# A routed mixture-of-experts layer: the last unit's tokens go through all experts, the other units get a fixed block per expert

## The chip, the core and the metric

One core of a Trainium2 chip runs the whole layer. The metric is the time of one execution on the device in microseconds (us); a profile of one more execution shows what each engine did. The engines are PE (matrix products, "PEld" its weight loads), DVE (VectorE), ACT (ScalarE), POOL (GpSimd) and SP, which here only issues transfers.

## The reference

`x` is 4 sequences of 1024 tokens with 64 features. Three layers follow each other (`ln` is a layer norm without scale):

```python
q, k, v = x @ Wq + bq, x @ Wk + bk, x @ Wv + bv
y = einsum(d_gamma * einsum(q, k), v) @ Wo + bo           # attention without softmax, decayed by a 1024 x 1024 table
h = where(y >= 0, y, a * y)
n = ln(h)                                                  # state space layer, 128 channels, scanned over the tokens
A = exp(-softplus(n @ Wd + bd)); u = (1 - A) * B * (n @ Wx + bx)
h = h + (C * scan(A, u)) @ Wy + by
n = ln(h)                                                  # 16 experts, hidden size 128, the best 2 of each token
probs = softmax(n @ gate_w + gate_b); the top 2, renormalised to sum 1 -> dispatch[token, expert]
h = h + sum_e dispatch[:, e] * ((silu(n @ w1[e]) * (n @ w2[e])) @ w3[e])
```

The reference computes all 16 experts for every token and weighs 14 of them with zero.

## The kernel before

The tokens are cut into four units: two pairs of sequences, each in two halves of 512 tokens, so a unit is 1024 tokens, 8 tiles of 128 rows. Attention, layer norms and the scan run unit after unit. The program of each engine is written out along a list of beats: `BEAT` says how many beats after the end of a unit's attention (`unit_end`) each step of it is due, with a second number for the last unit, and `due(name, m)` gives the units whose step falls in beat m. An engine works through its list strictly in order, with waits on semaphores.

The experts are routed. For each unit the two best experts of each token are found on DVE (`choose_marks`, `choose_one`), `count` ranks the tokens of each expert on PE, and `place` and `give_slots` turn this into a slot for each token and choice. Experts get whole blocks of 128 slots, 32 blocks a unit (`BLOCKS`); which expert owns a block is known only at run time (`spread`, `owner_rows`, `owners`). POOL then scatters the normed rows into a buffer in DRAM, one indirect transfer for each of 8 tiles and 2 choices (`scatter`), 16 a unit; each row goes with its rest for a product in two halves (`rows_high`, `rows_low`, 512 bytes).

Four blocks are a group, 8 groups a unit, 32 in all. A group passes four pieces (`expert_piece`): load of slots by SP (`load_slots`), transposes on PE (`turn_slots`) and a copy on ACT (`take_slots`); first products with w1 and w2 of the owner, a high and a low half of the weights, as fp32r (`hidden`); `silus` on ACT and `gated` on DVE; transposes of the activations (`turn_act`, `take_act`); second products (`result`), a copy by DVE (`take_result`) and a store to DRAM from ACT's queue (`store_results`). `FFN_RATES` says how many pieces fall in each beat from `FFN_BEAT` on, while the last unit's layers are still running; the rest follows behind the beats. When the eight groups of a unit are stored, POOL gathers the rows back with 16 indirect transfers (`gather`), in the order of `POOL_ORDER`; behind the last group DVE weighs and adds them (`combine`), and SP stores the output.

SP also fills the four slot buffers with zeros (8 transfers of 1 MB) and loads w1 and w2 in four parts through a stage in `xs`; ACT and POOL split each part into halves (`w12_high`, `w12_low`), on ACT in beats 14, 15, 31 and 36.

Of the kernel before, what the change touches and what calls it, by code (L numbers as in the profile page):

```python
# [6 lines left out]
F32R = mybir.dt.float32r  # L7
# [5 lines left out]
PE_ENGINE = mybir.EngineType.PE  # L13

P = 128
# [13 lines left out]
BLOCKS = 2 * UT + NE  # L29
GB = 4  # L30
GROUPS = BLOCKS // GB
ALL_GROUPS = UNITS * GROUPS
# [13 lines left out]
    "relu": (0, 0), "sq1": (2, 3), "std1": (2, 4), "tanh_table": (9, 6), "turned": (8, 5), "tanh": (11, 7),  # L46
    "keep": (11, 7), "half": (26, 21), "sqrt_table": (11, 15), "sq2": (17, 14), "std2": (18, 14), "high": (23, 15),
    "h": (22, 16), "center1": (3, 3), "turn": (6, 6), "d": (7, 7), "x": (9, 8), "b": (10, 9), "c": (13, 11),
    "out": (15, 13), "center2": (17, 14), "turn_h": (21, 15), "count": (24, 17), "owner_row": (31, 21),
# [3 lines left out]
    "place": (24, 17), "slots": (25, 17), "spread": (26, 17), "owners": (32, 22), "weights": (30, 27),  # L53
}
MIX_LAG = 1
# [5 lines left out]
W12_HIGH_BEATS = (14, 15, 31, 36)  # L61
# [14 lines left out]
def due(name, m):  # L76

    return [u for u in range(UNITS) if m - unit_end(u) == BEAT[name][u == UNITS - 1]]
# [12 lines left out]

def build_layer(nc, xT, dgT, wqk, vecs, wssm, wgate, rows, wvo, wy, w12, w3, out):
    with ExitStack() as ctx:
# [5 lines left out]

        slots_dram = [nc.dram_tensor(f"slots{r}", [BLOCKS * P, 2 * D], F32).ap() for r in range(UNITS)]  # L100
        results_dram = [nc.dram_tensor(f"results{r}", [BLOCKS * P, D], F32).ap() for r in range(UNITS)]
# [10 lines left out]
        n2 = sb("n2", [P, UT, D])  # L112
# [9 lines left out]
        ffn_rows = sb("ffn_rows", [P, 2, UT, 2 * D])  # L122
# [12 lines left out]
        w12_hi = sb("w12_hi", [P, NE * 2 * HID], F32R)  # L135
        w12_lo = sb("w12_lo", [P, NE * 2 * HID], F32R)
        w3_sb = sb("w3_sb", [P, NE * D])
        w12_stage = xs
# [12 lines left out]
        block_at = sb("block_at", [P, 1])  # L151
# [10 lines left out]
        r_b = sb("r_b", [P, UT])  # L162
# [4 lines left out]
        slot_i = sb("slot_i", [P, UNITS, 2, UT], I32)  # L167
        is_past = sb("is_past", [BLOCKS, NE])
        owner_col = sb("owner_col", [BLOCKS, 1])
        owner_i = sb("owner_i", [1, UNITS * BLOCKS], I32)  # L170
# [5 lines left out]
        slots = sb("slots", [P, SLOT_BUFS, GB, 2 * D])  # L176
        slots_t = sb("slots_t", [P, 2, GB, P], F32R)
        act_t = sb("act_t", [P, 2, GB, P])
        res = sb("res", [P, 2, GB, D])

        dead_kq = kq[:, 0].rearrange("p k t -> p (k t)")
        act = dead_kq[:, 0:2 * GB * HID].rearrange("p (s n c) -> p s n c", s=2, c=HID)
        silu = dead_kq[:, 2 * GB * P:4 * GB * P].rearrange("p (s n c) -> p s n c", s=2, c=HID)

        back_v = dg[:, 0].rearrange("p j t -> p (j t)").rearrange("p (u i k d) -> p u i k d", u=UNITS, k=2, d=D)
# [8 lines left out]
        ld_w12 = [sem(f"ld_w12_{i}") for i in range(4)]  # L194
# [25 lines left out]
        h2_done, h_done, hi_done, rows_done = sem("h2_done"), sem("h_done"), sem("hi_done"), sem("rows_done")  # L220
# [5 lines left out]
        w12_hi_done, w12_lo_done = sem("w12_hi_done"), sem("w12_lo_done")  # L226
        scattered = [sem(f"scattered{i}") for i in range(UNITS)]
# [3 lines left out]
        aturned, ain_done = sem("aturned"), sem("ain_done")  # L231
        res_done, res_read = sem("res_done"), sem("res_read")
        stored = [sem("stored0"), sem("stored1")]
        gathered = [sem(f"gathered{i}") for i in range(UNITS * COMBINES)]
# [12 lines left out]
        def rows_b(b):  # L247
            return slice(b * D, (b + 1) * D)

# [17 lines left out]


        def rows_low(eng, u):
            eng.wait_ge(hi_done, u + 1)  # L270
            eng.tensor_tensor(ffn_rows[:, u % 2, :, D:2 * D].bitcast(F32R), n2[:, :, :], ffn_rows[:, u % 2, :, 0:D],
                              ALU.subtract).then_inc(rows_done, 1)

        @block.sync
        def _(sp):
# [24 lines left out]
            for jj in range(4):  # L300
                load_dg(1, jj)

            def load_w12(i):
                for r in (0, D):
                    sp.dma_start(w12_stage[r:r + D, i % 2, :], w12[:, i * 1024:(i + 1) * 1024]).then_inc(ld_w12[i], 16)  # L305

            sp.wait_ge(v_proj, 4)
            sp.wait_ge(kq_proj, 8)
            load_w12(0)
            load_w12(1)  # L310

            sp.wait_ge(consts, 1)
            for r in range(UNITS):
# [4 lines left out]
            for i in range(2, 4):  # L318
                sp.wait_ge(w12_lo_done, i - 1)
                load_w12(i)  # L320
# [795 lines left out]
```

## Time and profile before

| | us |
|---|---|
| median of the runs (368.43 to 374.3) | 373.26 |
| the profiled execution | 373.72 |
| its span, first to last instruction | 372.0 |
| PE busy in it | 241.1 |
| DVE, ACT, POOL busy | 158.6, 113.3, 141.9 |

The span is what the profile's rows cover; some us lie around it. Busy times of engines overlap, and a busy PE need not run at its full clock: the profile gives the clock that was granted, 1.00 being full. A row of the timeline has start and duration in us, the engine and line, what it does, how often, and in brackets the idle time before it with what ended it.

### The profile page before, as it was taken

Reading aid. Unit: us, or ns where it says so; the run is one execution under the profiler, and the core shown is the slowest. Engines: PE = TensorE matmul, PEld = TensorE weight load, DVE = VectorE, ACT = ScalarE, POOL = GpSimd, SP = SyncE. Lnnn points to the kernel's source line nnn. Section 1 sums busy time; section 2 is a strip of 40 time slices with the busy share of each in tenths; the row PEclk is TensorE's granted clock in tenths of the full one; section 3 lists DMA queues with packets and bytes.
Section 4 is the critical chain, followed back from the end, with each engine's and each line's share of the span. In section 5 each row is a group of like instructions: output and inputs, shape, how many; then the busy total and the mean of one; then the engine's idle time right before and its main releaser. Section 6 shows DMA issues by size and latency. Waiting matters only on the chain.

```text
span 372.0 us, 4409 instructions
## 1 busy us (share of the span) xinstructions
PE 241.1 (65%) x1400; PEld 159.4 (43%) x1400; DVE 158.6 (43%) x291; ACT 113.3 (30%) x183; POOL 141.9 (38%) x158
## 2 busy tenths in 40 slices
PE   8999999879939844994296065189822994353000
PEld 7432333322412333774296065089722994253000
DVE  1545768799668805782372011014201331025411
ACT  2212461470235107832351122035301552020000
POOL 4001300338732760167307727700672007701770
PEclk9999999899978975899589558559955899556555
DMA  7906999001140122151233223234413442213410
GB/s 215 380 28 179 381 348 257 23 0 42 52 134 7 58 78 58 28 137 62 71 83 102 82 75 71 54 90 127 117 27 84 100 101 39 41 21 78 92 40 18
DMA packets 55061, 37.01 MB, mean 99 GB/s; under 512 B 24896, under 2 KB 49664, under 8 KB 55040
## 3 DMA queue, kind: packets, MB, share of 16 engines
q1 hardware_dynamic: 34048, 26.23, 23.3%
q0 software_dynamic: 4096, 6.30, 6.3%
q10 hardware_dynamic: 16896, 4.20, 5.5%
q8 instruction: 13, 0.21, 0.2%
q14 instruction: 8, 0.07, 0.1%
HBM read 18.89 MB, written 17.83 MB: 99 GB/s over the span
## 4 chain that ended last, share of the span: by engine, by line
PE 31%; another core or an unknown queue 25%; issue 13%; DVE 11%; SPq 7%; POOL 4%; DMA 4%; ACT 3%; ACTq 0%; POOLq 0%; DVEq 0%
PE ring L741 6%; PE acc L761 5%; SPq L316 5%; PE ring L610 4%; POOL dg L400 4%; PE acc L624 3%; PE ring L750 3%; DMA xs<-w 2%; DVE mixed L858 2%; PE ring L724 2%; DVE state L899 2%; PE ring L567 2%; PE side L583 2%; SPq L305 1%
## 5 line engine op out<-in xcount | busy, mean ns | idle before, releaser
L400 POOL DMA_INDIRECT dg<-results,slot_i x64 | 61.0, 953 | 85.8 <-issue 85.8
L390 POOL DMA_INDIRECT slots<-ffn_rows,slot_i x64 | 63.8, 997 | 52.6 <-DVE slot_i L956 34.4
L741 PE MATMUL ring<-w_hi,slots_t 128*128 x128 | 41.5, 348 | 30.3 <-issue 21.6
L980 DVE TENSOR_TENSOR kq<-ring,kq 128x512 f32<-128x512 f32 x32 | 22.1, 690 | 80.3 <-ACT kq L492 49.8
L761 PE MATMUL acc<-w_sb,act_t 128*128 x256 | 38.4, 301 | 15.0 <-DVE res L986 9.4
L858 DVE TENSOR_TENSOR mixed<-ring,dg 128x1024 f32<-128x1024 f32 x32 | 39.0, 1219 | 14.2 <-PE ring L610 14.2
L741 PEld LDWEIGHTS ring<-w_hi,slots_t 128*128 128x128 f32 x128 | 28.7, 224 | 36.4 <-issue 34.9
L761 PEld LDWEIGHTS acc<-w_sb,act_t 128*128 128x128 f32 x256 | 36.9, 222 | 17.1 <-issue 17.0
L741 PE MATMUL ring<-w_lo,slots_t 128*128 x128 | 37.8, 317 | 0.0
L624 PE MATMUL acc<-mixed,v 128*64 128x512 f32 x128 | 35.4, 632 | 3.7 <-ACT nT L427 2.2
L610 PE MATMUL ring<-kq 64*128 64x512 f32 x128 | 37.5, 663 | 0.0
L485 ACT ACTIVATE slots_t<-ring 128x512 fp32r<-128x512 f32 x32 | 19.1, 597 | 54.8 <-remote 37.0
L986 DVE COPY res<-acc 128x256 f32<-128x256 f32 x32 | 13.5, 423 | 49.9 <-remote 39.7
L492 ACT ACTIVATE kq<-ring 128x512 f32<-128x512 f32 x32 | 19.1, 598 | 46.2 <-remote 25.9
L724 PE MATMUL ring<-ident,slots 128*128 128x128 f32 x128 | 22.5, 305 | 15.9 <-issue 9.1
L382 POOL TENSOR_TENSOR w_lo<-xs,w_hi 128x1024 fp32r<-128x1024 f32 x4 | 9.4, 2368 | 60.8 <-ACT w_hi L479 60.8
L741 PEld LDWEIGHTS ring<-w_lo,slots_t 128*128 128x128 f32 x128 | 28.9, 226 | 0.0
L750 PE MATMUL ring<-ident,kq 128*128 128x128 f32 x128 | 22.7, 307 | 7.0 <-ACT act_t L498 4.8
L498 ACT ACTIVATE act_t<-ring 128x512 f32<-128x512 f32 x32 | 19.0, 594 | 23.0 <-remote 20.3
L724 PEld LDWEIGHTS ring<-ident,slots 128*128 128x128 f32 x128 | 17.1, 169 | 18.7 <-issue 18.6
L750 PEld LDWEIGHTS ring<-ident,kq 128*128 128x128 f32 x128 | 17.1, 161 | 8.7 <-issue 8.7
L650 PE MATMUL side<-nT,wssm_sb 64*128 64x512 f32 x64 | 18.0, 641 | 2.1 <-DVE drive L884 1.7
(129 smaller groups left out, 265.2 us busy)
## 6 DMA issues: line engine op xcount, KB each, us to landing
slots<-zeros SPq DMA_DIRECT2D x8, 1024.0 KB, 11.0
slots<-slots SPq DMA_DIRECT2D x32, 256.0 KB
dg<-dgT SPq DMA_DIRECT2D x8, 512.0 KB, 8.0
results<-res ACTq DMA_DIRECT2D x32, 128.0 KB
xs<-w SPq DMA_DIRECT2D x8, 256.0 KB, 6.6
xs<-xT SPq DMA_DIRECT2D x4, 256.0 KB, 6.6
slots<-ffn_rows,slot_i POOLq DMA_INDIRECT x64
dg<-results,slot_i POOLq DMA_INDIRECT x64
```

Of the source, the lines that this page charges most:

```text
L390: pool.indirect_dma_start(out=slots_dram[r], out_offset=bass.IndirectOffsetOnAxis(ap=slot_i[:, r, k, i:i + 1], axis=0), in_=ffn_rows[:, r ...
L400: pool.indirect_dma_start(out=back_v[:, r, i, k, :], out_offset=None, in_=results_dram[r], in_offset=bass.IndirectOffsetOnAxis(ap=slot_i[: ...
L485: s.activation(slots_t[:, n % 2].rearrange("p n c -> p (n c)"), ring[:, 0, :], ACT.Copy).then_inc(sin_done, 1)
L492: s.activation(silu[:, n % 2], h1, ACT.Silu).then_inc(silu_done, 1)
L610: mm = pe.matmul(ring[:, 2 * (step % 2) + b, :], kq[rows_b(b), hh, 0, j * P:(j + 1) * P], kq[rows_b(b), hh, 1, th * CW:(th + 1) * CW], sta ...
L624: mm = pe.matmul(acc[rows_b(b), :], v[:, u // 2, j, b, :], mixed[:, step % 2, b, :], start=j == 0, stop=j == JT - 1)
L724: mm = pe.transpose(ring[:, 0, k * P:(k + 1) * P], slots[:, n % SLOT_BUFS, k, :], ident[:, :])
L741: mm = pe.matmul(ring[:, 2 + k // 2, k % 2 * 2 * HID:(k % 2 + 1) * 2 * HID], slots_t[:, n % 2, k, :], w[:, bass.ds(experts[n][k] * (2 * HI ...
L750: mm = pe.transpose(ring[:, 1, k * P:(k + 1) * P], act[:, n % 2, k, :], ident[:, :])
L761: mm = pe.matmul(acc[:, k * D:(k + 1) * D], act_t[:, n % 2, k, :], w3_sb[:, bass.ds(experts[n][k] * D, D)], start=True, stop=True)
L858: dve.tensor_tensor(mixed[:, step % 2], ring[:, r:r + 2, :], dg[:, u % 2, j, :].unsqueeze(1).broadcast_to([P, BH, CW]), ALU.mult).then_inc ...
L980: dve.tensor_tensor(act[:, n % 2], both[:, :, HID:2 * HID], silu[:, n % 2], ALU.mult).then_inc(act_done, 1)
```

## The change

- The last unit isn't routed. Its normed rows are transposed (`turn_x`), its 16 dispatch weights for each token are formed (`dispatches`), transposed, stored to DRAM and spread over 64 partitions for each expert (`store_given`, `spread_given`, 4 MB in SBUF). Then 32 dense groups follow, 16 experts on two column halves of 256 tokens per sequence: first products with w1 from the rows and with w2 from the weighed rows (`weigh`, DVE), silu and product as before, second products that add up over the experts in one bank (`result_dense`). At the end DVE adds the residual, PE transposes, ACT copies (`end_sum`, `turn_sum`, `take_sum`). No scatter, gather, count or slots for this unit.
- The other three units keep 8 groups each, 24 in all. Each expert has one block of its own, whose weights lie in SBUF; what exceeds 128 tokens goes into 16 shared blocks, for which SP loads the weights of the owner, four loads a group (`load_weights`).
- First products are plain fp32, two blocks on the two row halves (64 partitions each), and come out transposed, so that the activations feed the second products directly. Rows are 256 bytes, slots are transposed in pairs (two transposes a group), the hidden halves alternate between two pairs of banks.
- Results are copied by ACT and stored from SP's queue. The halves of w1 and w2 with their stage and copies go; the zero fill is 3 transfers of 1 MB.
- `BEAT`, `FFN_BEAT`, `FFN_RATES` and the places of `combine` have new values.

The core of the diff:

```diff
-FFN_BEAT = 65
+FFN_BEAT = 66
-FFN_RATES = (2, 2, 2, 2, 2, 2, 2, 1, 2, 3, 1, 2, 2, 1, 3, 3, 4, 4, 7, 6, 3, 1, 3, 1)
-POOL_ORDER = ("s0", "s1", "s2", "s3", "g0", "g1", "g2", "g3")
+FFN_RATES = (2, 2, 0, 1, 2, 2, 5, 4, 3, 4, 1, 4, 3, 2, 4, 4, 2, 4, 3, 4, 4, 4, 5, 2)
+POOL_ORDER = ("s0", "s1", "s2", "g0", "g1", "g2")
+COMBINE_AFTER = (29, 31, 40, 47, 49, 53)
...
-                for k in range(GB):
-                    mm = pe.transpose(ring[:, 0, k * P:(k + 1) * P], slots[:, n % SLOT_BUFS, k, :], ident[:, :])
+                for q in range(PAIRS):
+                    mm = pe.transpose(slots_bank[:, q * P:(q + 1) * P],
+                                      slots[:, n % SLOT_BUFS, 2 * q:2 * q + 2, :].rearrange("p n d -> p (n d)"), ident[:, :])
...
-                for k in range(GB):
-                    for part, w in enumerate((w12_hi, w12_lo)):
-                        mm = pe.matmul(ring[:, 2 + k // 2, k % 2 * 2 * HID:(k % 2 + 1) * 2 * HID], slots_t[:, n % 2, k, :],
-                                       w[:, bass.ds(experts[n][k] * (2 * HID), 2 * HID)], start=part == 0, stop=part == 1)
+                for part in range(2):
+                    c = (part * PAIRS + q) * P
+                    for b in range(2):
+                        if g < OWN_GROUPS:
+                            w = w12_sb[rows_b(b), own_expert(g * GB + 2 * q + b)]
+                        else:
+                            w = w12_shared[rows_b(b), k % WEIGHT_BUFS, q]
+                        mm = pe.matmul(hidden_banks(n)[:, b, c:c + P], w[:, part * HID:(part + 1) * HID],
+                                       slots_t[rows_b(b), n % 2, q, :], start=True, stop=True)
...
+            def hidden_dense(n):
+                c, e = divmod(n - ROUTED, NE)
+                if c == 0:
+                    pe.wait_ge(weighed_done, e + 1)
+                pe.wait_ge(act_done, n - 1)
+                cols = slice(c * PAIRS * P, (c + 1) * PAIRS * P)
+                for part in range(2):
+                    for b in range(BH):
+                        x = weighed[rows_b(b), e, cols] if part else nT2[rows_b(b), cols]
+                        mm = pe.matmul(hidden_banks(n)[:, b, part * PAIRS * P:(part + 1) * PAIRS * P],
+                                       w12_sb[rows_b(b), e, part * HID:(part + 1) * HID], x, start=True, stop=True)
+                mm.then_inc(hid_done, 1)
+            def result_dense(n):
...
+                for b in range(BH):
+                    mm = pe.matmul(sum_bank(c)[rows_b(b), :], w3_sb[:, e * D:(e + 1) * D], act[:, n % ACT_BUFS, b, :],
+                                   start=e == 0, stop=e == NE - 1)
...
+            for n in range(ROUTED):
+                r, g = divmod(n, GROUPS)
+                behind = RES_LAG + 1 if g == 0 and r in LATE_PARTS else STORE_LAG
+                while n_stored <= n - behind:
+                    store_results(n_stored)
+                    n_stored += 1
                 load_slots(n)
+                if 1 <= g <= SHARED_GROUPS:
+                    load_weights(r, g - 1)
+                if n == GIVEN_AT:
+                    store_given()
+            for i, n in enumerate(range(n_stored, ROUTED)):
+                if i < GIVEN_LOADS:
+                    spread_given(i)
+                store_results(n)
```

## Rows read from the trace of the kernel before

**Rows 1.** The page: PE's busy time, then its clock in 40 slices (tenths).
```profile
PE 241.1 (65%) x1400; PEld 159.4 (43%) x1400; DVE 158.6 (43%) x291; ACT 113.3 (30%) x183; POOL 141.9 (38%) x158
...
PEclk9999999899978975899589558559955899556555
```
**Rows 2.** Windows: length, busy time and count by engine, granted clock, DMA share, GB/s.
```profile
31.00:66.00 35.00, 32.09 (x142) 10.80 (x138) 24.13 (x23) 14.53 (x20) 5.86 (x3) 1.00 1.02 314
66.00:128.00 62.00, 51.73 (x230) 18.37 (x230) 50.74 (x93) 21.39 (x33) 30.61 (x28) 0.92 0.14 43
...
221.70:262.30 40.60, 26.93 (x191) 25.43 (x190) 8.50 (x18) 12.95 (x24) 15.17 (x16) 0.73 0.35 86
262.30:306.20 43.90, 28.63 (x207) 26.74 (x207) 9.73 (x18) 14.60 (x27) 15.12 (x16) 0.77 0.36 86
```
**Rows 3.** Timeline of PE between two series, two neighbouring groups.
```profile
301.52 1.00 PE L761 MATMUL acc<-w_sb,act_t 128*128 x8
302.36 0.61 PE L724 MATMUL ring<-ident,slots 128*128 128x128 f32 x4
...
303.92 0.60 PE L750 MATMUL ring<-ident,kq 128*128 128x128 f32 x4
304.36 1.00 PE L761 MATMUL acc<-w_sb,act_t 128*128 x8
```
**Rows 4.** Timeline of POOL: s2's first transfer, g3's first and last.
```profile
159.46 0.98 POOL L390 DMA_INDIRECT slots<-ffn_rows,slot_i  x1 [4.27 <-DVE slot_i L956]
...
342.36 1.14 POOL L400 DMA_INDIRECT dg<-results,slot_i  x1 [16.46 <-issue]
...
361.58 0.94 POOL L400 DMA_INDIRECT dg<-results,slot_i  x1 [0.30 <-issue]
```
**Rows 5.** Windows between and inside series, columns as in rows 2.
```profile
242.00:262.00 20.00, 18.66 (x131) 17.93 (x132) 6.08 (x13) 9.67 (x18) 0.00 (x0) 0.79 0.43 109
...
228.00:242.00 14.00, 1.67 (x9) 1.17 (x9) 0.87 (x2) 1.19 (x2) 10.39 (x11) 0.57 0.19 46
269.00:286.00 17.00, 3.49 (x16) 2.69 (x14) 0.74 (x2) 1.54 (x3) 9.96 (x11) 0.55 0.22 46
```
**Rows 6.** Timeline within g2: PE's transposes and ACT's steps.
```profile
309.81 0.60 ACT L485 ACTIVATE slots_t<-ring 128x512 fp32r<-128x512 f32 x1 [1.73 <-issue]
...
310.92 0.61 PE L724 MATMUL ring<-ident,slots 128*128 128x128 f32 x4
...
314.83 0.60 ACT L492 ACTIVATE kq<-ring 128x512 f32<-128x512 f32 x1 [4.42 <-remote]
...
329.04 0.60 ACT L485 ACTIVATE slots_t<-ring 128x512 fp32r<-128x512 f32 x1 [9.33 <-remote]
```
**Rows 7.** Timeline of PE: the first product after the stop in s2.
```profile
184.04 1.12 PE L696 MATMUL side<-ident,hT 128*128 128x128 f32 x4 [12.50 <-DVE n L878]
```
**Rows 8.** Timeline of DVE: the last step of the kernel.
```profile
365.27 0.42 DVE L1001 TENSOR_TENSOR h<-h,dg 128x256 f32<-128x256 f32 x1
```
**Rows 9.** Chain that ended last: start, us, records of three shapes.
```profile
20.21 1.06 PE ring L610 x4
21.27 1.01 PE acc L624 x4
...
69.78 1.10 PE turn L637 x8
```
**Rows 10.** Timeline: ACT's wait for staged w12, PE's first products behind it.
```profile
63.69 1.06 ACT L479 ACTIVATE w_hi<-xs 128x1024 fp32r<-128x1024 f32 x1 [11.11 <-DMA xs<-w]
...
66.05 1.98 PE L624 MATMUL acc<-mixed,v 128*64 128x512 f32 x4 [1.49 <-ACT nT L427]
```
**Rows 11.** Groups by line: busy, mean ns of one, idle before.
```profile
L980 DVE TENSOR_TENSOR kq<-ring,kq 128x512 f32<-128x512 f32 x32 | 22.1, 690 | 80.3 <-ACT kq L492 49.8 <-issue 30.5
```
**Rows 12.** Timeline of SP's queue: four weight loads in a row.
```profile
29.73 2.39 SPq L305 DMA_DIRECT2D xs<-w  x4
```
**Rows 13.** Timeline of ACT at the end of s0.
```profile
105.87 0.60 ACT L436 ACTIVATE squares<-turn 128x512 f32<-128x512 f32 x1 [8.52 <-remote]
```

More of the change, by code:

```diff
@@ L76, in due @@
 def due(name, m):
-    return [u for u in range(UNITS) if m - unit_end(u) == BEAT[name][u == UNITS - 1]]
+    return [u for u in range(UNITS) if m - unit_end(u) == BEAT[name][u == LAST] and not (u == LAST and name in ROUTING)]
 def expert_pieces_at(m):
@@ L89, with out_order @@
 EARLY_PIECES = sum(len(expert_pieces_at(m)) for m in range(BEATS))
+def out_order():
+    order = []
+    routed = [("routed", r, m) for r in range(PARTS) for m in range(COMBINES)]
+    for n in range(ALL_GROUPS + 1):
+        if n + RES_LAG - 1 in END_AT:
+            order.append(("dense", LAST, END_AT.index(n + RES_LAG - 1)))
+        order += [part for part, after in zip(routed, COMBINE_AFTER) if after == n]
+    return order
+OUT_ORDER = out_order()
 def build_layer(nc, xT, dgT, wqk, vecs, wssm, wgate, rows, wvo, wy, w12, w3, out):
@@ L348, in _ @@
+            done = 0
+            for kind, r, m in OUT_ORDER:
+                if kind == "routed":
+                    done += 1
+                    sp.wait_ge(combined, done)
+                else:
+                    sp.wait_ge(summed, m + 1)
+                for b in range(BH):
+                    out_tiles(r, m * LAST_TILES, LAST_TILES, b)
+            sp.wait_ge(out_done, 16 * BH * len(OUT_ORDER))
         @block.gpsimd
@@ L526, in _ @@
                     take_kq(1, PROJ1_BEATS[m])
-                for u in due("high", m):
-                    rows_high(u)
                 for u in due("h", m):
@@ L765, in expert_piece, with turn_sum @@
+            def turn_sum(c):
+                pe.wait_ge(sum_done, c + 1)
+                if c == 0:
+                    pe.wait_ge(given_done, 1)
+                for t in range(PAIRS):
+                    mm = pe.transpose(side[:, c, t * P:(t + 1) * P], sum_t[:, c, t * P:(t + 1) * P], ident[:, :])
+                mm.then_inc(sum_turned, 1)
             def expert_piece(n, piece):
-                if piece == 0 and n < ALL_GROUPS:
+                if piece == 0 and n < ROUTED:
                     turn_slots(n)
-                if piece == 1 and 1 <= n <= ALL_GROUPS:
-                    hidden(n - 1)
@@ L770, in expert_piece @@
-                if piece == 2 and 2 <= n <= ALL_GROUPS + 1:
-                    turn_act(n - 2)
-                if piece == 3 and n >= 3:
-                    result(n - 3)
+                if piece == 1 and 1 <= n <= ROUTED:
+                    for q in range(PAIRS):
+                        hidden(n - 1, q)
+                if piece == 1 and ROUTED < n <= ALL_GROUPS:
+                    hidden_dense(n - 1)
+                if piece == 2 and n >= RES_LAG:
+                    (result if n < ROUTED + RES_LAG else result_dense)(n - RES_LAG)
@@ L775, in _ @@
+                if piece == 3 and n in TURN_AT:
+                    turn_sum(TURN_AT.index(n))
             pe.wait_ge(consts_pool, 2)
@@ L828, in _ @@
                     expert_piece(n, piece)
-            for piece_no in range(EARLY_PIECES, (ALL_GROUPS + 3) * PIECES):
+            for piece_no in range(EARLY_PIECES, (ALL_GROUPS + RES_LAG) * PIECES):
                 expert_piece(*divmod(piece_no, PIECES))
```

435 lines of the change are left out of this document (262 added, 173 removed), and 3 rows, old and new, of the table BEAT.

## Prediction

> **What bounds the kernel now.** I read the page's busy line and its clock line first [rows 1]. PE is busy for 241 of 372 us. The clock line stands at full level for the first third; from there on it falls and rises several times. The first 128 us are attention, with PE nearly full; the expert groups come after, so the question is what stops PE there.
>
> Next I cut the span into stages, the expert stage at the starts of POOL's series of gathers [rows 2]. Each of the first two of these stretches holds eight groups, and takes 40.6 and 43.9 us, while PE has 27 to 29 us of work in it. Undisturbed groups follow each other every 2.84 us: two neighbouring result products start at 301.52 and 304.36 [rows 3]. Eight of these are 22.7 us, so 17.9 and 21.2 us of each stretch are lost.
>
> The POOL timeline says where. POOL issues eight series of 16 indirect DMAs, four scatters (s0 to s3) and four gathers (g0 to g3), some 20 us each; s2 begins at 159.46, g0 at 221.7 (where I cut the stages), g3 runs from 342.36 to 362.5 [rows 4]. Windows laid inside and between the series [rows 5] show PE busy for 18.66 of 20 us where POOL is idle, and for 1.67 of 14 and 3.49 of 17 us in the later part of g0 and g1. The timeline of g2 [rows 6] shows the form of it: PE's transposes are recorded at 310.92, yet ScalarE, which only waits for them, takes them at 329.04; its silu comes 5 us after its copy of slots. So while a series runs, from 5 to 12 us after its start, what PE hands to ScalarE and VectorE comes 5 to 18 us late. What does this I can't see in the trace; I take its price from the rows. After s2 PE waits 12.5 us in one piece [rows 7].
>
> The end is g3: the last group is done at 339, then come a whole gather, the last sums (end 365.7, [rows 8]) and the output, up to 372.0. The profiled run took 373.72 us, 1.7 more than its span; the median of the runs shown is 373.26, so the two can be taken as one.
>
> **The change, part by part.** *Fewer series.* s3 and g3 go. g3 lies bare in the tail. s3's loss and a part's worth of groups go with it. Six series stay, in the order s0, s1, s2, g0, g1, g2. Their instructions are the same in number and kind, so I give them the same length.
>
> *Before s2.* The staged w12 halves go, with ScalarE's and POOL's copies of them. ScalarE waited 11.1 us for one load at 63.69, and unit 2's first products started 1.5 us late and at the lower clock (1.98 us for four records instead of the 1.01 of [rows 9]) [rows 10]; with the next four records I count 3 us off. On the other side s2 now becomes due after 25 instead of 17 expert pieces (four pieces are one group): 6.25 groups for 4.25. The zero fill falls from 8 MB to 3 MB; nothing else waited for it, so that is nothing.
>
> *A routed group.* Before: four transposes of slots, eight first products, four transposes of the activations (0.44 us to the next product), eight records of second products (0.84): 2.84 [rows 3]. After: two transposes, first products as 16 records of 64 rows by 128 columns, the same eight records of second products, no transposes of activations. The first products aren't in the trace. Lower end: four 64-row records of 512 columns take 1.06 us [rows 9]; they stream as many columns in all as the 16 records here, so 1.06. Upper end: eight 128-row records of 128 columns take 1.10 us [rows 9], so 16 without overlap of the halves take 2.2. The row halves plainly overlap in the first row (0.27 us a record at four times the columns), so I take a value near it, 1.3. Two transposes are half of 0.44. Group: 0.25 + 1.3 + 0.85 = 2.4 us; ends 2.1 and 3.3. The other engines stay below that: ScalarE copies, applies silu (0.60, [rows 6]) and copies again, at most 1.8 us in all, and VectorE has one product of 0.69 [rows 11]. SP gets stores and, for a shared group, four weight loads at some 0.6 each [rows 12] with two issues of 0.37, so 3.1 us; an own group costs it 0.75. A part makes 15.4 us for SP against 19.2 for PE: hidden, and up to 12 us a part if PE were faster than SP's waits allow.
>
> *The dense part.* 32 groups (16 experts, two halves of 256 columns). First products: 8 records of 64 rows by 256 columns, again the same columns as the 1.06 row. Second products: four 128-row records of 256 columns on column halves; the row for 512 columns is 1.01 [rows 9], so half, 0.5 (upper end 1.0). Together 1.6 us a group; ends 1.5 and 2.1. Silu and the product (0.60 + 0.69) run one group behind in the other pair of banks and fit under it; VectorE's 16 weighings (I take 0.69 each, like the product of the same shape) raise its load to 1.4 in the first half, still under 1.6. PE waits for nothing but its own product two groups back, so without a series PE sets the pace: 51.2 us.
>
> The Trainium skill, "TensorEngine Tiling (Array Packing)", Key Properties, says that row tiles load weights and multiply in parallel, and that a change of the tiling mode drains the engine. By the first half a routed group would be 2.1 and the whole some 7 us shorter; by the second a dense group, which changes mode twice, would keep a fixed part that doesn't halve with the columns, about 0.1 us by the 1.01 row, or 3 us in all. The attention rows change shape at every step too and hold whatever that costs.
>
> *The last unit's own work* after s2 (last product, output product, centring, logits, transposes of rows and weights) is about 6 us of PE, an estimate from rows of those shapes: 1.0 for each product of 512 columns [rows 9], 0.44 for four transposes [rows 3]. The weights' path over DRAM (store, then 4 MB spread by SP) must be there by the first dense group; SP comes to it two to three groups ahead. I set nothing, with an upper end of 13 us (4 MB at the 314 GB/s of the stretch from 31 to 66 us, [rows 2]).
>
> *The series that stay.* s2: 12.5 us of PE idle [rows 7], I take 13. g0 falls among routed groups: 17.9, like g0 before. g1 falls on the last routed and first dense groups, g2 on dense groups alone. A dense group has one handoff from PE to ScalarE where the group before had four to the other engines, so more gets through; I take 15 and 12. The bounds are 5, my estimate for nothing but some us at the lower clock after each series, and 21 [rows 2].
>
> *The tail.* From the last dense group: silu, product, second products some 2 us, sum, transposes and copy 1.3, and from the last VectorE step to the end 6.3 as now [rows 8]: 9.6. The routed sums stand earlier, in the dense stretch.
>
> **The sum.** s2 starts at 159.5 − 3 + (6.25 × 2.4 − 4.25 × 2.84 = 2.9) = 159.4. Work after it: 17.75 routed groups × 2.4 = 42.6, dense 51.2, last unit 6, together 99.8. Series: 13 + 17.9 + 15 + 12 = 57.9. Tail 9.6. That is 326.7 of span, and with the 1.7 around it **328 us**.
>
> **Rivals.**
> - *Dense groups run through the series.* If one handoff per group is enough, g1 and g2 cost 5 each: 27 − 10 = 17 less, 311; with the routed group at 2.1 too, 24 × 0.3 = 7 less, 304. For it: attention, with few handoffs, still had PE work for 51.7 of 62 us with two series in it [rows 2]. Against: ScalarE was held 8.5 us even there, at the end of s0 [rows 13].
> - *The row halves overlap wholly*, 2.1 a group, the rest as forecast: 321. This is where the skill's page points, and the 1.06 row speaks for it; short records with a weight load each speak against.
> - *They hardly overlap at 128 columns*: 3.3 a group, 24 × 0.9 = 22 more: 350. The record count (16 for 8) speaks for it.
> - *The dense stage waits for its weights* or SP falls behind: up to 13 more, 341.
> - *Slower than before: PE stays at the lower clock.* At the lower level four records take 1.98 instead of 1.01 [rows 9, 10], so the 93.8 us of routed and dense products nearly double, and the whole is near 415. Short products with waits between speak for it; the clock already falls in every series. It decides above 381, that is once the stage does more than about 60% of its work at the lower level (53 of 90). Against it: undisturbed groups, with gaps like these, do return to full clock, and these groups have more columns per wait.
>
> **Chances.** Forecast as it stands (317 to 339) 0.42; halves overlap wholly 0.13; dense through the series 0.18; halves hardly overlap 0.12; late weights 0.08; lower clock 0.07. The range 298 to 357 holds the first five but for their ends. Faster by over 2% (below 366, about what a measurement of this kernel can tell from no change) 0.86; within 2% 0.07, where two of the dear cases meet; slower 0.07.
>
> **What would show it.** Right: six series on POOL, the last with dense groups beneath it; routed groups every 2.4 us and dense ones every 1.6 where POOL is idle; no idle stretch at 52 to 64 us on ScalarE; PE's last product within 10 us of the end. Wrong: a dense pace above 2.5 us with POOL idle, a granted clock of 0.5 through the dense stage, PE idle before the first dense group for VectorE's weighing, or the end set by g2's sums. If the late handoffs don't appear in the dense stage, the loss was bound to the number of handoffs, and the time is near 305.

## The result and the profile after

The median of ten runs is 366.15 us (362.75 to 375.75), of the kernel before in the same sessions 373.19; the ratio is 0.982, interval 0.976 to 0.988. Some runs of a kernel, here the three from 370.8 up, show a lower granted clock and are some per cent longer; the ratios are taken from the others. The forecast was 328 with 298 to 357. The profiled execution took 365.63 us, its span is 363.9.

The page of the changed kernel, busy line and clock line, to be read beside [rows 1]: PE is busy 41 us longer, and the clock is down about as often.

```profile
PE 282.0 (77%) x1641; PEld 164.3 (45%) x1641; DVE 164.9 (45%) x289; ACT 105.0 (29%) x186; POOL 97.5 (27%) x119
...
PEclk9999999999968995799555585558955568569998
```

The sizes of the groups are as forecast. In the timeline of PE, two second products of routed groups at full clock are 2.35 us apart (the next two 2.6), against the 2.84 of [rows 3] and a forecast of 2.4; two of dense groups are 1.65 apart (forecast 1.6). At the lower clock (0.50) a routed group takes 4.34.

```profile
198.66 1.97 PE L873 MATMUL turn<-w_sb,act 128*128 x8
...
203.00 1.97 PE L873 MATMUL turn<-w_sb,act 128*128 128x64 f32 x8
...
249.89 1.16 PE L850 MATMUL ring<-slots_t,w_sb 64*128 64x128 f32 x16
250.98 1.10 PE L873 MATMUL turn<-w_sb,act 128*128 128x64 f32 x8
251.92 0.39 PE L814 MATMUL acc<-ident,slots 128*128 128x128 f32 x2
252.24 1.16 PE L850 MATMUL ring<-slots_t,w_sb 64*128 64x128 f32 x16
253.33 1.10 PE L873 MATMUL turn<-w_sb,act 128*128 128x64 f32 x8
...
339.66 0.65 PE L908 MATMUL turn<-act,w_sb 128*64 128x256 f32 x4
...
341.31 0.65 PE L908 MATMUL turn<-act,w_sb 128*64 128x256 f32 x4
```

Windows cut at the starts of s2, g0, g1 and g2 (length, busy time and count of PE, PEld, DVE, ACT, POOL, then granted clock, DMA share, GB/s, as in [rows 2]) give PE's idle time: 12.1, 13.0, 15.2 and 9.7 us, 50 in all.

```profile
165.40:203.90 38.50, 26.44 (x158) 21.78 (x157) 11.72 (x31) 13.21 (x23) 15.58 (x17) 0.61 0.31 79
203.90:255.60 51.70, 38.67 (x265) 32.50 (x267) 7.79 (x15) 14.29 (x32) 15.14 (x17) 0.63 0.32 75
255.60:294.80 39.20, 24.05 (x140) 18.52 (x139) 7.72 (x12) 7.03 (x15) 15.08 (x16) 0.59 0.69 149
294.80:324.50 29.70, 19.97 (x104) 9.89 (x102) 13.30 (x23) 4.67 (x8) 16.00 (x16) 0.68 0.13 27
```

The new thing is in the next windows: the four stretches at the lower clock (0.50) behind the same four starts, with their sum. PE is busy in them for 81 us.

```profile
174.00:211.50 37.50, 29.32 (x160) 25.15 (x162) 11.19 (x30) 11.44 (x22) 14.63 (x17) 0.50 0.28 68
218.30:249.00 30.70, 20.60 (x119) 16.99 (x117) 4.49 (x10) 8.30 (x18) 4.06 (x5) 0.50 0.29 70
262.70:296.80 34.10, 20.39 (x90) 14.77 (x90) 7.26 (x12) 6.26 (x13) 11.18 (x13) 0.50 0.62 132
307.10:324.10 17.00, 10.70 (x42) 5.63 (x44) 7.58 (x13) 2.28 (x4) 6.46 (x7) 0.50 0.11 23
sum 119.30, PE 81.01 PEld 62.53 DVE 30.51 ACT 28.28 POOL 36.34; mean PE 20.25 PEld 15.63 DVE 7.63 ACT 7.07 POOL 9.08
```

The kernel before had five such stretches behind its starts, with 36 us of PE work in all; those behind s2 and g0, and the sum of the five:

```profile
175.20:188.90 13.70, 4.86 (x24) 4.86 (x25) 4.14 (x12) 4.88 (x8) 3.87 (x5) 0.50 0.21 56
...
229.80:250.30 20.50, 8.23 (x37) 7.60 (x38) 2.48 (x6) 4.02 (x7) 8.90 (x10) 0.50 0.24 59
...
sum 92.20, PE 35.71 PEld 33.60 DVE 14.03 ACT 18.65 POOL 38.19; mean PE 7.14 PEld 6.72 DVE 2.81 ACT 3.73 POOL 7.64
```

Before, the clock was back after 5 to 9 us of work behind a stop; now it takes 11 to 29. A routed group takes 4.34 us there against 2.35, so about half of this time is the price: some 40 us, where it was 18.

The stop itself, in g0 (203.87 to 223.6 in the timeline of POOL). First PE, then ACT; "issue" marks idle time in which the engine waited for nothing that the profile shows, "remote" a wait that the profile ascribes to no engine of this core:

```profile
212.06 1.10 PE L873 MATMUL turn<-w_sb,act 128*128 128x64 f32 x8
...
213.45 0.79 PE L850 MATMUL ring<-slots_t,w_shared 64*128 64x128 f32 x9
214.57 0.37 PE L850 MATMUL ring<-slots_t,w_shared 64*128 64x128 f32 x1 [0.33 <-issue]
215.96 0.39 PE L850 MATMUL ring<-slots_t,w_shared 64*128 64x128 f32 x2 [1.03 <-issue]
...
218.82 0.37 PE L850 MATMUL ring<-slots_t,w_shared 64*128 64x128 f32 x1 [0.33 <-issue]
227.09 1.97 PE L873 MATMUL turn<-w_sb,act 128*128 128x64 f32 x8 [7.91 <-ACT res L585]
```

```profile
212.41 0.38 ACT L573 ACTIVATE slots_t<-acc 128x256 f32<-128x256 f32 x1 [0.81 <-remote]
225.19 0.60 ACT L579 ACTIVATE silu<-ring 128x512 f32<-128x512 f32 x1 [12.40 <-remote]
```

ACT's silu waits only for first products that ended at 212.1, and starts at 225.2. And PE itself crawls inside one group of 16 first products, with no wait between them ("issue"): from 214.57 records come with gaps of a third of a us to 1.1 us between them. So it is not only the handoffs that are late.

### The profile page after: what moved, and what is told of

Its sections match the earlier page's. It is cut to its first block, busy times and chain, and to the rows that moved or that the text cites. A ratio compares the mean times of both kernels' runs of the same rounds, so it can differ in the third digit from the quotient of the medians.

```text
span 363.9 us, 4635 instructions
## 1 busy us (share of the span) xinstructions
PE 282.0 (77%) x1641; PEld 164.3 (45%) x1641; DVE 164.9 (45%) x289; ACT 105.0 (29%) x186; POOL 97.5 (27%) x119
## 4 chain that ended last, share of the span: by engine, by line
PE 63%; issue 14%; another core or an unknown queue 11%; DVE 8%; ACT 3%; DMA 1%; SPq 0%; POOL 0%; DVEq 0%; ACTq 0%; POOLq 0%
PE ring L896 12%; PE ring L850 10%; PE turn L873 9%; PE ring L691 7%; PE acc L705 6%; PE acc L908 3%; PE side L731 3%; PE turn L908 2%; PE ring L648 2%; PE acc L814 2%; DVE state L1061 2%; PE side L664 2%; PE side L766 1%; DVE mixed L1020 1%
## 5 line engine op out<-in xcount | busy, mean ns | idle before, releaser
L482 POOL DMA_INDIRECT slots<-n,slot_i x48 | 47.4, 987 | 132.4 <-DVE slot_i L1125 118.7
L1149 DVE TENSOR_TENSOR act<-ring,silu 128x512 f32<-128x512 f32 x56 | 38.4, 689 | 93.3 <-ACT silu L579 68.1
L491 POOL DMA_INDIRECT back_v<-results,slot_i x48 | 46.2, 963 | 83.6 <-DMA results<-res 69.9
L579 ACT ACTIVATE silu<-ring 128x512 f32<-128x512 f32 x56 | 33.3, 597 | 94.7 <-PE ring L896 40.9
L873 PE MATMUL turn<-w_sb,act 128*128 128x64 f32 (+1 forms) x192 | 38.1, 363 | 20.0 <-issue 12.1
L873 PEld LDWEIGHTS turn<-w_sb,act 128*128 128x128 f32 x192 | 34.1, 267 | 27.8 <-issue 18.3
L896 PE MATMUL ring<-nT,w_sb 64*128 64x256 f32 x128 | 26.7, 499 | 9.7 <-issue 7.8
L850 PE MATMUL ring<-slots_t,w_shared 64*128 64x128 f32 x192 | 22.6, 348 | 9.5 <-issue 9.4
L896 PE MATMUL ring<-dg,w_sb 64*128 64x256 f32 x128 | 22.6, 435 | 0.0
L814 PE MATMUL acc<-ident,slots 128*128 128x128 f32 x48 | 12.1, 344 | 12.4 <-ACT slots_t L573 10.5
L850 PE MATMUL ring<-slots_t,w_sb 64*128 64x128 f32 x192 | 21.1, 385 | 0.0
```

Source lines behind the costliest of these rows:

```text
L482: pool.indirect_dma_start(out=slots_dram[r], out_offset=bass.IndirectOffsetOnAxis(ap=slot_i[:, r, k, i:i + 1], axis=0), in_=n2[:, r % 2, i ...
L491: pool.indirect_dma_start(out=back_v[:, r, i, k, :], out_offset=None, in_=results_dram[r], in_offset=bass.IndirectOffsetOnAxis(ap=slot_i[: ...
L579: s.activation(silu[:, n % 2], hidden_banks(n)[:, :, 0:PAIRS * P], ACT.Silu).then_inc(silu_done, 1)
L814: mm = pe.transpose(slots_bank[:, q * P:(q + 1) * P], slots[:, n % SLOT_BUFS, 2 * q:2 * q + 2, :].rearrange("p n d -> p (n d)"), ident[:, :])
L850: mm = pe.matmul(hidden_banks(n)[:, b, c:c + P], w[:, part * HID:(part + 1) * HID], slots_t[rows_b(b), n % 2, q, :], start=True, stop=True)
L873: mm = pe.matmul(result_bank(n)[:, k * D:(k + 1) * D], act[:, n % ACT_BUFS, k % 2, k // 2 * P:(k // 2 + 1) * P], w, start=True, stop=True)
```

## The experiments

Times are medians; that of the kernel before, run beside each, was 372.4 to 375.7.

**What the series cost: e1_no_series, g3_before_no_series.** One scatter or two gathers are left of each series, in the changed kernel and in the one before.

```diff
-                for i in range(UT):
-                    for k in range(2):
+                for i in range(1):
+                    for k in range(1):
                         pool.indirect_dma_start(
                             out=slots_dram[r], ...
```

> Each of the six series of POOL keeps one scatter, or two gathers, of its 16 indirect transfers; the rest of the rows stay zero and the results are not the layer's; all other work, all handoffs and all waits stay. Behind s2's start PE of the changed kernel is idle for 50 us of 195, and of its work there some 70 us are done at the lower clock, which costs half of that, 35 us. Theory A (all of it hangs on the series: stops, and the lower clock that follows each): about 366 - 50 - 30 - 8 = 278 us, range 270 to 295, granted clock above 0.95. Rival B (the weight loads, the spread of the given weights and SP's order hold PE back, and the series only coincide with it): above 330.

> The kernel before with one scatter, or two gathers, left of the 16 in each of its eight series, as in e1_no_series (271.8 us); the rest of the rows stay unscattered and ungathered, so results are not the layer's. It shows what the change does to the other work alone. Theory (the change takes away series, and pays for it with dense products): of 373 go 73 idle between s2 and the last group, some 11 at the lower clock, 15 in attention and 20 of g3 in the tail: about 254, so that without any series the change would cost some 15 us. Rival (the cheaper routed groups of the change carry it): 275 or more.

Measured: 271.8 us (266.1, 267.4, 276.2 and 276.6) and 250.2 (249.8 to 250.6). By the profiled executions (365.6 and 267.4, 373.7 and 250.4) the theories hold, the second with a cost of 17 for 15: six series cost the changed kernel 98 us, eight cost the one before 123, 15 to 16 each in either. Without any series the change makes the kernel 17 slower: PE has 12 us more work behind s2 (102.6 against 90.4, counted at full clock), 14 go to the lower clock, and PE is idle for 8 less. What the change brings is two series less, 25; 25 less 17 are the 8 between the two profiled executions. The 14 are 27 us of PE's work that are done at the lower clock even here, behind a single wait of 2.7 us for slots (before 170.92). The kernel before without its series has no wait over 1 us between s2 and its last group, and its clock does not fall there.

```profile
171.80:199.10 27.30, 27.30 (x170) 23.75 (x167) 4.14 (x6) 8.18 (x18) 1.88 (x2) 0.50 0.66 158
```

s2 also tells what s0 and s1 cost: without series it starts at 139.28 in the changed kernel, with them at 165.44, 26 later. Timelines of POOL, first e1_no_series, then the changed kernel, then g3_before_no_series (140.11, against 159.46 in [rows 4], 19 later):

```profile
139.28 1.21 POOL L482 DMA_INDIRECT slots<-n,slot_i  x1 [29.26 <-DVE slot_i L1127]
```

```profile
165.44 1.20 POOL L482 DMA_INDIRECT slots<-n,slot_i  x1 [24.33 <-DVE slot_i L1125]
```

```profile
140.11 0.99 POOL L390 DMA_INDIRECT slots<-ffn_rows,slot_i  x1 [4.33 <-DVE slot_i L956]
```

**Pauses in the series: e2_chunks4, f1_before_chunks4, f2_chunks8, f3_chunks2.** POOL waits for the landing of every four transfers; in f1 the same in the kernel before; in f2 after eight, in f3 after two.

```diff
                         pool.indirect_dma_start(
                             out=slots_dram[r], ...).then_inc(scattered[r], 16)
+                    if i % 2 == 1 and i < UT - 1:
+                        pool.wait_ge(scattered[r], 16 * 2 * (i + 1))
```

> Nothing is left out: POOL waits after every fourth indirect transfer until the four have landed, a pause of about 1.7 us three times in a series. Theory A1 (what holds PE's handoffs builds up while POOL issues without a pause, and clears in a pause): stops of at most 5 us per series where they are 12 now, little time at the lower clock, 300 to 335 us. Rival (each transfer holds PE whether or not there are pauses, or the pause is too short to clear it): the stops stay, each series lasts 5 us longer, 366 to 375.

> The kernel before with the same pauses as in e2_chunks4: POOL waits after every fourth indirect transfer until the four have landed; nothing is left out. Theory A1 (the uninterrupted series hold PE in both kernels): its 73 us of idle PE between s2 and the last group shrink by 45 to 50, g3 in the tail gets 5 longer, so about 325; the change is then worth some 30 us once the stops are gone, against 7 with them. Rival (the new kernel is helped by the pauses because of its own order): before stays above 355.

> The changed kernel with one pause in each series, after the eighth transfer, where e2_chunks4 (296.7 us) had three; nothing is left out. Theory A1 (what holds PE builds up over the first 5 to 10 us of an uninterrupted series): eight transfers last 10 us, so PE is held for the last 2 to 5 us of each half: between the two, 315 to 345. Rival (any one pause clears it as well as three): 297 to 305. Rival (only the three pauses' length counts): 340 to 350.

> The changed kernel with a pause after every second transfer, seven in a series, each series some 7 us longer than with three pauses; nothing is left out. Theory A1: with four to a chunk nothing is held any more, so more pauses only make the series longer, which is hidden: 293 to 302. Rival (PE is still held within chunks of four): 280 to 290.

Measured: 296.7 us (ratio to before 0.793, 0.787 to 0.800), 313.5 (0.839, 0.833 to 0.844), 339.9 (0.905, 0.895 to 0.916) and 296.0 (0.793, 0.788 to 0.798). So 16, 8, 4 and 2 transfers in a row give 366, 340, 297 and 296. The pause is 1.6 us, here in g0 of e2_chunks4 on POOL:

```profile
182.96 0.94 POOL L493 DMA_INDIRECT back_v<-results,slot_i  x1 [0.30 <-issue]
185.50 0.94 POOL L493 DMA_INDIRECT back_v<-results,slot_i  x1 [1.60 <-DMA back_v<-results,slot_i]
```

Three such pauses in each of six series give back 69 of the 98 us. The transfers are the same, and each series lasts longer; it is their unbroken run that holds PE. With pauses in both, the change is worth 17 us (313.5 to 296.7), not the 30 expected: the kernel before gained 59 from the pauses, 10 more than thought. Its g3, with pauses 25 us long, still lies bare in the tail, where PE has no work. That g3 makes up most of the 17 is argued; no run takes it out alone.

```profile
279.00:316.00 37.00, 0.00 (x0) 0.00 (x0) 9.97 (x21) 0.00 (x0) 15.76 (x16) 0.50 0.21 44
```

**What a pause has to be: g2_memset_pause, h2_short_pause.** POOL clears a spare tile of its own in place of the wait, for 1.8 us or for 0.2.

```diff
+        pad = sb("pad", [P, 2048])        # h2_short_pause: [P, 128]
...
+                    if i % 2 == 1 and i < UT - 1:
+                        link(pool.memset(pad[:, :], 0.0))
```

> The changed kernel with a memset of 128 x 2048 elements on POOL (about 1.8 us) after every fourth indirect transfer, in place of the wait for their landing in e2_chunks4; nothing is left out. Theory A1 (POOL's back-to-back issue of indirect transfers is what holds PE; any other 2 us on POOL clears it): 294 to 302. Rival (POOL has to stand idle, or the landing has to be waited for): 340 to 366.

> g2_memset_pause (294.1 us) with a memset of 128 x 128 elements, 0.2 us, after every fourth indirect transfer in place of 1.8 us; nothing is left out. Theory (what holds PE needs some time without POOL's transfers to clear): little clears in 0.2 us, 340 to 366. Rival (any other instruction of POOL between transfers clears it at once): 292 to 300.

Measured: 294.1 us (0.782, 0.776 to 0.789) and 361.1 (352.5 to 364.5). POOL need not stand idle and need not wait. But 0.2 us of other work between fours clears little (352.5 to 364.5 us, against 362.8 to 375.8 without any pause). How long between 0.2 and 1.6 us a pause has to be was not measured. Here are two fours in h2_short_pause:

```profile
175.40 0.96 POOL L483 DMA_INDIRECT slots<-n,slot_i  x1 [0.30 <-issue]
176.35 0.23 POOL L487 MEMSET pad<- 128x128 f32 x1
176.86 0.97 POOL L483 DMA_INDIRECT slots<-n,slot_i  x1 [0.28 <-POOL pad L487]
```

**The clock in the kernel as changed: e3_bursts, e4_rows128, g1_wide.** Bursts of bf16 products behind three of the stops; first products of routed groups as 128 rows by 64 columns, or as 64 rows by 256, in place of 64 by 128.

```diff
+                if n in (8, 14, 23) and q == 0:                       # e3_bursts
+                    for i in range(24):
+                        pe.matmul(hidden_banks(n)[:, 0, 0:2 * P], ones[:, :], ones_w[:, :], start=True, stop=True)
...
-                        mm = pe.matmul(hidden_banks(n)[:, b, c:c + P], w[...], slots_t[rows_b(b), n % 2, q, :], ...)
+                        mm = pe.matmul(hidden_banks(n)[:, b, c:c + P // 2], w[...], slots_t[:, n % 2, q, b * P // 2:(b + 1) * P // 2], ...)   # e4_rows128
+                        mm = pe.matmul(hidden_banks(n)[:, b, c:c + PAIRS * P], w[...], slots_t[rows_b(b), n % 2], ...)                        # g1_wide
```

> Nothing is left out: ahead of the first products of groups 8, 14 and 23 (the first that PE comes to behind the stops of s2, g0 and g1) stand 24 more PE products of 128 rows by 256 columns in bf16, some 2.6 us each time at full clock and 5 us at the lower one. Theory A2 (the clock comes back late because of what the new routed groups keep PE busy with): it is back at the end of each burst, the 26, 20 and 16 us at the lower clock shrink to about 6, which saves about 8 each, less 4 for the burst: about 354. Rival (the clock does not follow PE's work): the groups stay at the lower clock and the bursts cost 15: 381.

> The first products of routed groups run as 16 records of 128 rows by 64 columns in place of 16 of 64 rows by 128 columns, so they sum two blocks and leave half of the columns as they were: results are not the layer's; all handoffs and all other work stay. Theory A2 as the form of the record (row halves keep the clock down): at full clock a group costs about the same, and the clock returns within 8 us behind a series as in the kernel before: 340 to 352. Rival (any group of this pace does the same): 362 to 372.

> The changed kernel, series as they are, with the first products of routed groups as 4 records of 64 rows by 256 columns in place of each 8 of 64 by 128 (two blocks then share one expert's weights, so the results are not the layer's); columns streamed, handoffs and all other work stay. Theory A2 as the form of the record: e4_rows128 with 64 columns a record stayed at the lower clock for 136 us, so with 256 columns the clock comes back sooner than with 128: the 26, 20 and 14 us behind s2, g0 and g1 shrink to 10 or less, which saves 5 to 8 each: 340 to 354. Rival (the form does not matter): 362 to 370.

Measured: 360.0 us (0.964, 0.957 to 0.972), 393.8 (383.6 to 400.2) and 364.1 (0.979, 0.972 to 0.986). The first burst, in the timeline of PE in e3_bursts, runs at the lower clock; the group right behind it is at the full one, where the changed kernel did this group and three more at the lower:

```profile
192.39 4.95 PE L848 MATMUL ring<-ones_w,ones 128*128 128x256 bf16 x24
197.27 1.16 PE L856 MATMUL ring<-slots_t,w_sb 64*128 64x128 f32 x16
```

So the clock does follow what PE is given: in the stretches behind s2, g0 and g1 the work at the lower clock is 38 us, bursts included, where it was 70, and some 6 us are gained after the cost of the bursts. The two forms missed: 256 columns on row halves changed nothing (82 us of work at the lower clock, for 81), and 64 columns on whole rows made it far worse. In e4_rows128 PE is busy for 114 of 136 us in one stretch, which holds the stops of s2, g0 and g1, and the clock never comes back in it, nor in the 30 us inside it that have hardly a gap:

```profile
184.80:321.30 136.50, 113.76 (x518) 107.02 (x520) 25.68 (x55) 30.63 (x64) 40.36 (x43) 0.50 0.37 87
...
254.00:284.00 30.00, 29.80 (x143) 29.61 (x142) 3.46 (x5) 6.05 (x13) 8.88 (x10) 0.50 0.52 121
```

**Which products of a routed group: h1_second_wide, h4_first_128x256**, both on top of e2_chunks4, where stops no longer blur it: the second products in the form of the dense ones, or the first ones on whole rows with 256 columns.

```diff
+                for b in range(2):                                                                     # h1_second_wide
+                    mm = pe.matmul(result_bank(n)[rows_b(b), :], w3_sb[:, e * D:(e + 1) * D], act[:, n % ACT_BUFS, b, :], ...)
...
+                    mm = pe.matmul(hidden_banks(n)[:, b, c:c + PAIRS * P], w[...], slots_t[:, n % 2], ...)   # h4_first_128x256
```

> e2_chunks4 (296.7 us) with the second products of routed groups in the form of the dense ones: two products of 128 rows with 64 columns of weights over 256 columns of activations, on column halves, in place of four with 128 columns of weights over 64 (pairs of blocks share an expert, results come out transposed, so the results are not the layer's). A group gets 0.45 us shorter on PE at full clock, 24 x 0.45 = 11 in all. Theory A2b (the second products, 64 columns a record, keep the clock down behind a stop): the 43 us of busy PE at the lower level between 155 and 220 in e2_chunks4 shrink to 15 or less: about 272. Rival (the first products do): the lower level stays for 35 us or more of that stretch: about 286.

> e2_chunks4 with the first products of routed groups as four products of 128 rows by 256 columns in place of eight of 64 by 128 (blocks are summed, results are not the layer's); a group costs about 0.5 us more on PE at full clock, 24 x 0.5 = 12 in all. Theory A2c (the first products on row halves keep the clock down): the 43 us of busy PE at the lower level between 155 and 220 shrink to 15 or less, as in the kernel before: 290 to 296. Rival: they stay and cost double: 315 or more.

Measured: 293.7 us (0.786, 0.755 to 0.816) and 295.1 (0.792, 0.776 to 0.808). The window from 155 to 220, in e2_chunks4, h1_second_wide and h4_first_128x256:

```profile
155.00:220.00 65.00, 56.24 (x390) 48.40 (x388) 18.11 (x43) 23.48 (x50) 30.23 (x33) 0.66 0.45 109
```

```profile
155.00:220.00 65.00, 44.85 (x384) 28.89 (x383) 20.71 (x47) 24.30 (x55) 30.07 (x32) 0.84 0.57 132
```

```profile
155.00:220.00 65.00, 54.10 (x319) 47.68 (x319) 19.18 (x44) 23.73 (x54) 28.01 (x30) 0.89 0.53 124
```

The granted clock rises from 0.66 to 0.84 and 0.89, so either half of the group, done in the other form, brings it back; the two together keep it down. Which property of them counts stays open: width alone did nothing in g1_wide. The time hardly follows: neither is more than 3 us under e2_chunks4. h1 was thought to make 272; its PE works 11 us less in this window and stands idle instead, so something other than PE sets the pace there.

**Does the clock pay once the stops are gone: f4_chunks4_fill, h3_fill1, g4_early_spread, i1_memset_fill2, i2_memset_fill4.** One to four bf16 products ahead of each routed group, with landing waits (f4: 3, h3: 1, g4: 2 and the given weights spread earlier) or with the memset (i1: 2, i2: 4).

```diff
+                if q == 0:
+                    for i in range(3):       # h3: 1, g4: 2, i1: 2, i2: 4
+                        pe.matmul(hidden_banks(n)[:, 0, 0:2 * P], ones[:, :], ones_w[:, :], start=True, stop=True)
...
-GIVEN_AT = ROUTED - 2
+GIVEN_AT = ROUTED - 6                        # g4 alone
+                if n >= ROUTED - GIVEN_LOADS:
+                    spread_given(n - ROUTED + GIVEN_LOADS)
```

> e2_chunks4 with three more PE products of 128 rows by 256 columns in bf16 ahead of each routed group's first products, 0.11 us each at full clock, 24 x 0.32 = 8 us in all at most; nothing is left out. Theory A2 (what the routed groups keep PE busy with does not bring the clock back; in e2_chunks4 it stands at the lower level for 62 us of that stage without a long stop): the lower level shrinks to at most 20 us, which saves about 18 and costs 8: 285 to 290. Rival (the clock follows the stops alone): 302 to 306.

> f4_chunks4_fill (301.1 us) with one added bf16 product of 128 rows by 256 columns for each routed group instead of three: 2.6 us in all at full clock; nothing is left out. Theory (one is enough to bring the clock back, and what was lost to three is kept): 288 to 294. Rival (one is too little, the lower level stays as in e2_chunks4): 297 to 301.

> e2_chunks4 with two short bf16 products ahead of each routed group's first products (three in f4_chunks4_fill), and with the given weights stored four groups earlier and spread beside the last four loads of slots; nothing is left out. Theory (in f4_chunks4_fill the clock was up again, and what it gained was lost to waits for the spread weights, 4.1 us at 239, and behind them): 284 to 294. Rival (the earlier spread takes the queues from the slots and the gathers, and the routed groups wait instead): 296 to 304.

> g2_memset_pause (294.1 us: a memset of 1.8 us on POOL after every fourth indirect transfer) with two added bf16 products of 128 rows by 256 columns ahead of each routed group's first products, 5 us in all at full clock; nothing is left out. There PE works 81 us at the lower clock. Theory A2 (that time is the remaining price of the stops): 81 shrink to some 35, which saves 23 and costs 5: 274 to 280. Rival (waits for loads take the place of it, as in f4_chunks4_fill): 290 to 300.

> The same with four added products for each routed group, 10 us in all at full clock; nothing is left out. Theory A2: no more time at the lower clock than with two, so 5 us more than i1_memset_fill2. Rival (two are too few to bring the clock back, four do it): faster than i1_memset_fill2, 275 to 285.

Measured: 301.1 us, 299.6, 313.2, 290.2 (287.4 to 298.0; ratio 0.778, 0.767 to 0.788) and 293.0 (0.787, 0.779 to 0.795). The clock came up in f4 (0.87 in the window from 155 to 220, against 0.66 in e2_chunks4; with one product, h3, it is 0.61), the time did not come down. PE is idle for 14 us of that window where it was for 9. It waits for slots as before (3.06 us, for 2.71), and, at the first dense groups, longer for the weighed rows (4.12 us, for 1.70), whose weights, 4 MB, SP loads over the same queue as the slots:

```profile
196.34 0.44 PE L820 MATMUL acc<-ident,slots 128*128 128x128 f32 x2 [3.06 <-DMA slots<-slots]
...
239.31 1.22 PE L905 MATMUL ring<-nT,w_sb 64*128 64x256 f32 x4 [4.12 <-DVE dg L1170]
```

Spreading earlier (g4) moved these waits to the slots (4.48 us before 219.95) and cost 12 more. With the memset, which does not hold POOL for landings, the clock rose as well (150 to 220, g2_memset_pause, then i1_memset_fill2; over the whole of every run 0.855 to 0.900, then 0.891 to 0.935):

```profile
150.00:220.00 70.00, 61.25 (x405) 52.95 (x406) 18.73 (x44) 24.65 (x53) 45.60 (x43) 0.59 0.51 115
```

```profile
150.00:220.00 70.00, 59.84 (x472) 50.59 (x473) 19.52 (x45) 25.30 (x55) 45.49 (x43) 0.76 0.52 122
```

i1 has the lowest median, 4 us under g2, but the runs of the two overlap (287 to 298, 291 to 299); of the 17 expected most did not show. By the medians i1 is 76 us faster than the kernel as changed, and the fastest whole kernel here.

## Why the prediction was wrong

**Group sizes: right, the routed one in part by luck.** 2.35 to 2.6 for 2.4, 1.65 for 1.6. Of the 2.35, the first products take 1.09 (249.89 to 250.98) where the sum had 1.3, the second 0.94 for 0.85 and the transposes 0.32 for 0.25, so two misses cancel. The Trainium skill, "TensorEngine Tiling (Array Packing)", Key Properties, pointed to 2.1 by parallel row tiles; for the first products the trace agrees, 1.09 against the 1.06 of full overlap, and the rest of the group is what makes it 2.35. The work behind s2 and the tail come to 109.4 in the sum; e1_no_series takes 126.4 from s2 to its end (139.3 to 265.7), 14 of them for the lower clock: 112.7.

**The series that stay: the step that failed.** The sum had 13 + 17.9 + 15 + 12 = 57.9 for s2, g0, g1 and g2. Idle time and half of the work at the lower clock behind each give 26.7, 23.3, 25.4 and 15.1, together 90.5, 33 more. PE's idle time was about right; the return of the clock was not. s2's 13 was the wait of [rows 7] alone, with nothing for the clock behind it. g0's 17.9 was read from groups of the kernel before, and carried their return of the clock with it: by the windows 13.7 of idle time [rows 2] and 4.1, half of the 8.23 us above. The 15 and 12 were scaled down from it; at the same shares the four terms hold some 47 us of idle time, where 50 was measured, and 10 for the clock. But the new groups return later: 40 us instead of 10. Those 30 are most of the miss. I had kept the old groups' recovery, and behind s2 none, while I changed what the groups are made of; the sentence "undisturbed groups, with gaps like these, do return to full clock" was argued from the wrong groups.

**s2's start: missed by 6** (165.4 for 159.4). The wait for staged w12 is gone, as forecast (ScalarE is idle for 9.1 us up to 62.29 all the same, now for PE's products), and unit 2's products came 0.9 earlier (65.13 for 66.05 of [rows 10]), not 3; then s0 and s1 took 26 where they took 19 before. I had priced no change in the attention's own series.

**The tail: too dear.** From the end of the last first products (357.8) to the end 6.1, not 9.6: behind the last copy (361.3) stand 2.6 us, where the sum had 6.3. So 328 + 33 for the series + 6 at s2 + 1.5 for the dense groups' 0.05 − 3.5 comes to 365.

**Rivals.** The time lies outside the range, in *within 2%*, which had 0.07 for two of the dear cases meeting; it came there by another way. *PE stays at the lower clock* had 0.07 and 415, and was nearest in kind: it did 81 of 144 busy us behind s2 there, 40 of 104 us of work by full clock, where the rival was to decide from 60%. *Dense groups run through the series*: no, in g2 three of them took 5 to 6.4 us each; its stop was the shortest all the same. *Late weights*: hardly seen in the kernel as changed, where the stop of g1 lasts until 275.4, just ahead of the first dense products at 283.05; a wait of 4.12 us for the weighed rows appears when the stops go (f4). *Halves hardly overlap* is excluded by the 1.09, and *halves overlap wholly* had the overlap right and the 2.1 wrong.

**What two series less are worth.** Forecast was a gain of 45; the two series less brought 25, and the rest of the change cost 17, 14 of them at the lower clock.

## What to carry to other kernels

A loss read from a trace belongs to the instructions that it was read with: when a change gives PE other products, its return to full clock after a wait has to be priced anew, with the span between the two levels as the bound. Before a kernel is rebuilt to have fewer long series of indirect transfers, try it with a pause of some 1.6 us after every four: here that was worth 60 us in the kernel before and 69 in the changed one, far more than the rebuilding.

## What was not expected of the hardware

An unbroken run of indirect transfers on POOL slows PE in two ways from 5 to 10 us after its start: what PE signals arrives up to 13 us late (212.1 to 225.2), and its own instructions come about 0.7 us apart. Eight in a row still show it (340 us), four little of it (297, and two in a row 296), with 1.6 us of idle time or 1.8 us of other work on POOL in between; 0.2 us does not do (361). What the two share inside the chip no run here shows. The Trainium skill, "Perfetto Trace Analysis", Per-engine timelines, says that the end of a TensorE instruction is worked out and not observed, so that part of the 13 us may lie in products that ended later than shown. The spacing of 0.7 us is read from starts alone.

The clock can stay at the lower level through 29.8 us of work in 30 (254 to 284 in e4_rows128), and come back within one group of another form (h4_first_128x256: 0.89 over a stretch with two waits of more than 3 us). The Trainium skill, "TensorE: Matmul & The Clock Gate", HAM oscillation, tells of waits that throw the clock back again and again; the rows agree for the falls (PE idle for 7.91 us up to 227.09, then eight records in 1.97 us instead of 1.10). h1_second_wide and h4_first_128x256 add that the form of the work decided here how long it stayed down.
